# A recommender tower: the last group's layers in fp32r halves, and another order of ids, tables and weights in the opening

**Profile.** How to read it: one execution, slowest core, us unless ns; L and a number is a source line. 1 busy time by engine, 2 the same in 40 slices (tenths; PEclk the granted TensorE clock), 3 DMA queues, 4 the chain that set the end, 5 groups by cost and what they waited for, 6 DMA issues and landing times.

```text
span 377.6 us, 7583 instructions
## 1 busy us (share of the span) xinstructions
PE 348.2 (92%) x3152; PEld 344.1 (91%) x3152; DVE 238.3 (63%) x207; ACT 158.8 (42%) x270; POOL 254.7 (67%) x277
## 2 busy tenths in 40 slices
PE   0557797999999999999999999999999999999997
PEld 0556687999999999999999999999999999999986
DVE  3599839882499436981499346963599148945321
ACT  2666965234352344225253344334333425235411
POOL 4777777757775777757774777777777777775210
PEclk9989999999999999999999999999999999999999
DMA  8999545535533642425433542544443542547010
GB/s 178 282 250 278 165 146 102 103 95 172 102 75 93 190 94 71 96 69 182 97 68 91 193 90 66 101 132 137 99 89 98 176 94 69 111 107 213 23 23 1
DMA packets 60501, 45.50 MB, mean 120 GB/s; under 512 B 47468, under 2 KB 52782, under 8 KB 59444
## 3 DMA queue, kind: packets, MB, share of 16 engines
q1 hardware_dynamic: 50733, 27.12, 28.3%
q0 software_dynamic: 8768, 17.45, 18.2%
q10 hardware_dynamic: 967, 0.46, 0.9%
HBM read 39.61 MB, written 5.20 MB: 119 GB/s over the span
## 4 chain that ended last, share of the span: by engine, by line
PE 83%; DMA 6%; issue 3%; DVE 3%; POOL 2%; SPq 2%; ACT 1%; DVEq 0%; ACTq 0%
PE ps_g L442 34%; PE ps_g L486 21%; PE ps_t L455 7%; PE ps_m L505 5%; PE ps_m L506 5%; PE ps_m L507 5%; DMA ids_by_table<-in_ids_t_dram 4%; PE ps_g L500 2%; POOL emb L407 2%; DMA emb<-in_tbl_dram,ids_all 2%; DVE table_low L718 1%; PE ps_t L559 1%; PE ps_g L568 1%; PE ps_m L559 1%; DMA gram_dram<-gram 1%
## 5 line engine op out<-in xcount | busy, mean ns | idle before, releaser
L407 POOL DMA_INDIRECT emb<-in_tbl_dram,ids_all x264 | 250.2, 948 | 94.9 <-issue 77.4
L658 DVE TENSOR_TENSOR onehot<-ids_by_table,ps_m 128x2048 fp32r<-128x2048 int32 x76 | 169.5, 2280 | 23.0 <-ACT h L878 13.1
L442 PE MATMUL ps_g<-onehot,table_high 125*128 125x256 f32 x608 | 149.5, 288 | 21.9 <-DVE table_low L718 18.2
L442 PE MATMUL ps_g<-onehot,table_low 125*128 125x256 f32 x608 | 145.4, 282 | 0.0
L442 PEld LDWEIGHTS ps_g<-onehot,table_high 125*128 125x128 f32 x608 | 116.7, 192 | 23.5 <-issue 22.0
L442 PEld LDWEIGHTS ps_g<-onehot,table_low 125*128 125x128 f32 x608 | 116.7, 192 | 0.0
L486 PE MATMUL ps_g<-featT 128*104 128x104 f32 x960 | 91.0, 255 | 2.8 <-ACT gram L852 1.6
L486 PEld LDWEIGHTS ps_g<-featT 128*104 128x104 f32 x960 | 89.5, 172 | 3.9 <-ACT gram L852 1.8
L852 ACT ACTIVATE gram<-ps_g 104x832 f32<-104x832 f32 x60 | 51.7, 863 | 41.1 <-PE ps_g L486 37.5
L806 ACT ACTIVATE featT<-ps_g 128x512 f32<-128x512 f32 (+1 forms) x40 | 23.0, 576 | 69.7 <-PE ps_g L442 68.5
L455 PE MATMUL ps_t<-ident,emb 128*128 128x128 f32 x264 | 40.8, 273 | 0.7 <-DVE featT L670 0.4
(11 more groups left out here) (62 smaller groups left out, 253.2 us busy)
## 6 DMA issues: line engine op xcount, KB each, us to landing
gram_dram<-gram SPq DMA_DIRECT2D x60, 84.5 KB
ids_by_table<-in_ids_t_dram SPq DMA_DIRECT2D x4, 1152.0 KB
table_raw<-in_tbl_dram SPq DMA_DIRECT2D x10, 448.0 KB
emb<-in_tbl_dram,ids_all POOLq DMA_INDIRECT x264
ids_by_table<-in_ids_t_dram SPq DMA_DIRECT2D x3, 1280.0 KB
ids_by_table<-in_ids_t_dram SPq DMA_DIRECT2D x1, 1024.0 KB
w_raw<-in_W_top_dram SPq DMA_DIRECT2D x1, 1024.0 KB, 28.1
w_last<-in_W_top_dram SPq DMA_DIRECT2D x1, 1024.0 KB, 6.6
```

The costliest lines, as they stand in the source:

```text
L407: pool.indirect_dma_start(out=emb[:, slot, k, :], out_offset=None, in_=tables[GATHERED_TABLES[f]][:, :], in_offset=bass.IndirectOffsetOnAx ...
L442: last = nc.tensor.matmul(onehot_rows(q, i, 1), part[:, table, k * DIM:(k + 1) * DIM], onehot[0:OH_PARTS, n % ONEHOT_BUFS, k, :], start=(k ...
L658: nc.vector.tensor_tensor(onehot[:, n % ONEHOT_BUFS, :, :], ids_by_table[:, first_table(q) + i, :].unsqueeze(1).to_broadcast(shape), ps_ro ...
```

**Timings so far.**

- median of 3 runs: 377.7 us (377.7 to 377.76)
- the profiled execution's own time: 379.8 us
- its span in the profile: 377.6 us
- TensorE (PE) busy: 348.2 us, 92%
- GpSimd (POOL) busy: 254.7 us, 67%
- VectorE (DVE) busy: 238.3 us, 63%
- ScalarE (ACT) busy: 158.8 us, 42%
- chain that ended last: PE 83%, DMA 6%, issue 3%, DVE 3%, POOL 2%

**Computes.**

```python
e = jnp.stack([tbl_0[ids[:, 0]], ..., tbl_25[ids[:, 25]]], axis=1)      # 2048 x 26 x 128
combined = jnp.concatenate([r_dense_features[:, None, :], e], axis=1)   # 2048 x 27 x 128
interactions = jnp.einsum('bfd,bgd->bfg', combined, combined)
z = interactions[:, iu, ju]                                             # 351 pairs, f < g
h = jnp.concatenate([z, r_dense_features], axis=1)                      # 479
h = jnp.maximum(h @ W_top1 + b_top1, 0.0)                               # 512
h = jnp.maximum(h @ W_top2 + b_top2, 0.0)                               # 256
y = h @ W_top3                                                          # 1
```

**Change tried.** It has four parts. (1) In the last group the layers run over both tiles at once, in fp32r halves with the weights that are there; the loads of `w1_last` and `w2_last` go away, and the second tile's pairs are asked for k-tile by k-tile on three queues, and split by k-tile. (2) The ids of group 0 are loaded as ten rows, one for each table, cast to fp32r and spread over the partitions by TensorE into PSUM, where VectorE reads them. (3) Group 0 looks up tables 8 and 9 first, with the raw table in one fp32 product instead of two fp32r ones, so that they need no split in the opening; their split follows later in group 0. (4) The weights' splits move from group 0 into group 1, between its one-hots on VectorE and between its copies on ScalarE.

```diff
-EARLY_TABLES = 3
-EARLY_IDS = 2
+LATE_TABLES = 2
+N_SPLIT = N_ONEHOT - LATE_TABLES
+def table_of(q, i):
+    return (N_SPLIT + i) % N_ONEHOT if q == 0 else first_table(q) + i
...
+        def late_table(n):
+            table, part = N_SPLIT + n // 2, table_halves[n % 2]
+            return (ps_m[1][0:OH_PARTS, :], table_raw[:, table, part], table_high[:, table, part],
+                    table_low[:, table, part])
...
@@ sync
             for i in range(N_ONEHOT):
-                if i == EARLY_TABLES:
-                    sp.dma_start(*group_ids(0, EARLY_IDS, N_ONEHOT)).then_inc(group_ids_loaded, 16)
-                src = tables[ONEHOT_TABLES[i]].rearrange("(p k) d -> p (k d)", k=OH_ROWS)
+                table = table_of(0, i)
+                src = tables[ONEHOT_TABLES[table]].rearrange("(p k) d -> p (k d)", k=OH_ROWS)
...
-            sp.wait_ge(onehot_used, ONEHOTS_AT[GROUPS])
-            sp.dma_start(w1_last[:, :, :], weights[0][0]).then_inc(last_weights_loaded, 16)
-            sp.dma_start(w2_last[:, :, :], weights[1][0]).then_inc(last_weights_loaded, 16)
...
-            for move in KT_BLOCKS[0]:
-                sp.dma_start(*last_block(*move)).then_inc(last_x1_packed[1][0], 16)
+            for kt in range(PAIR_KT):
+                sp.dma_start(*last_block(*KT_BLOCKS[kt][0])).then_inc(last_x1_packed[1][kt], 16)
...
@@ tensor
+            def spread_ids(i):
+                table = table_of(0, i)
+                nc.tensor.matmul(ps_m[i % 2][:, 0:GCOLS], ident_r[:, table:table + 1].to_broadcast([N_ONEHOT, 128]),
+                                 ids_cast[:, :], start=True, stop=True).then_inc(ids_spread, 1)
...
                 for k in range(OH_ROWS):
+                    dims = slice(k * DIM, (k + 1) * DIM)
+                    if q == 0 and i < LATE_TABLES:
+                        last = nc.tensor.matmul(onehot_rows(q, i, 1), table_raw[:, table, dims], rows[:, k, :].bitcast(fp32),
+                                                start=(k == 0), stop=(k == OH_ROWS - 1))
+                        continue
...
+                if q == 0 and i + 3 < ONEHOTS[0]:
+                    pe.wait_ge(onehot_made, n + 2)
+                    spread_ids(i + 3)
...
+            def last_layer1(kt):
+                n = KT_ROWS[kt]
+                for m in range(M1):
+                    w = slice(m * 128, (m + 1) * 128)
+                    last = split_products(last_h1_banks[m], w1_high[0:n, kt, w], w1_low[0:n, kt, w],
+                                          x1_high[0:n, kt, :], x1_low[0:n, kt, :], kt == PAIR_KT, kt == PAIR_KT - 1)
+                    if kt == PAIR_KT - 1:
+                        last.then_inc(last_h1_made, 1)
...
             layer2(LAST - 1)
...
-            last_layer1(0, [PAIR_KT] + list(range(PAIR_KT)))
+            last_layer1(PAIR_KT)
             pe.wait_ge(last_gram_copied[0], CHUNKS)
             pe.wait_ge(last_gram_copied[1], CHUNKS)
-            for b in range(SLOTS):
-                last_layer3(b, b)
-            last_layer2(0)
-            last_layer1(1, [PAIR_KT])
...
-            last_layer1(1, range(PAIR_KT))
-            last_layer2(1)
...
+            last_layer3(0, 0)
+            last_layer3(0, 1).then_inc(y_made, 1)
+            for kt in range(PAIR_KT):
+                pe.wait_ge(last_x1_high, 1 + kt + 1)
+                pe.wait_ge(last_x1_low, 1 + kt + 1)
+                last_layer1(kt)
+            last_layer2()
...
@@ vector
-            make_onehot(0, 0)
-            for i in range(N_ONEHOT):
...
-                if i + 1 < N_ONEHOT:
-                    make_onehot(0, i + 1)
+            make_onehots(0, 0, LATE_TABLES + 1)
+            for i in range(N_SPLIT):
+                split_table(i)
+                if LATE_TABLES + 1 + i < N_ONEHOT:
+                    make_onehot(0, LATE_TABLES + 1 + i)
...
+                    for i in range(ONEHOT_BUFS, ONEHOTS[q]):
+                        make_onehot(q, i)
+                        if q == 1 and i - ONEHOT_BUFS < len(WEIGHT_PARTS) - 1:
+                            split_weights(i - ONEHOT_BUFS)
...
@@ scalar
-            act.dma_start(*group_ids(0, 0, EARLY_IDS)).then_inc(early_ids_loaded, 16)
+            act.dma_start(ids_by_table[0:N_ONEHOT, 0, :], ids_t[0:1, :].rearrange("o (i s) -> (o i) s", i=N_ONEHOT))\
+                .then_inc(first_ids_loaded, 16)
...
                 for i in range(ONEHOTS[q]):
-                    if q == 0 and EARLY_TABLES + i < N_ONEHOT:
-                        split_table(EARLY_TABLES + i)
+                    if q == 0 and i < N_SPLIT:
+                        split_table(i)
                     if q == 0 and i == N_ONEHOT - 1:
-                        split_weights(0)
-                        split_weights(1)
+                        split_late_table(0)
+                        split_late_table(1)
+                    if q == 1 and i % 2 == 0:
+                        split_weights(i // 2)
                     if i % 2 == 1 or i == ONEHOTS[q] - 1:
                         copy_products(q, i // 2)
                     for k in batches_after(q, i):
                         copy_transposes(q, k)
```

More of the change, by code:

```diff
@@ L161, in build @@
         row_id_int = sb("row_id_int", [128, OH_ROWS], i32)
+        row_id = sb("row_id", [128, OH_ROWS])
+        ident_r = sb("ident_r", [N_ONEHOT, N_ONEHOT], fp32r)
         x1 = sb("x1", [128, KT1, GCOLS])
+        with nc.sbuf_tensor("ids_cast", [N_ONEHOT, GCOLS], fp32r) as ids_cast:
+            pass
         x1_high = sb("x1_high", [128, KT1, GCOLS], fp32r)
@@ L199, in build @@
         row_ids_made = sem("row_ids_made")
+        row_ids_cast = sem("row_ids_cast")
         rows_placed = sem("rows_placed")
+        ids_casted = sem("ids_casted")
+        ids_spread = sem("ids_spread")
         setup_done = sem("setup_done")
@@ L230, in build @@
         y_copied = sem("y_copied")
-        last_weights_loaded = sem("last_weights_loaded")
         last_x1_packed = [[sem(f"last_x1_packed{b}_{kt}") for kt in range(PAIR_KT)] for b in range(SLOTS)]
+        last_x1_pool = [sem(f"last_x1_pool{kt}") for kt in range(PAIR_KT)]
+        last_x1_high = sem("last_x1_high")
+        last_x1_low = sem("last_x1_low")
         last_h1_made = sem("last_h1_made")
-        last_h1_even = sem("last_h1_even")
-        last_h1_odd = sem("last_h1_odd")
+        last_h1_high = sem("last_h1_high")
+        last_h1_low = sem("last_h1_low")
         last_h2_made = sem("last_h2_made")
-        last_h2_even = sem("last_h2_even")
-        last_h2_odd = sem("last_h2_odd")
+        last_h2_copied = [sem(f"last_h2_copied{m}") for m in range(M2)]
         out_stored = sem("out_stored")
@@ L293, in h_bank @@
             return ps_m[m % 2][:, 0:GCOLS]
-        last_h1_banks = [ps[:, 0:TILE] for ps in ps_t + ps_m]
-        last_h2_banks = [ps_g[1][:, m * CHUNK // 2, :] for m in range(M2)]
-        last_y = ps_g[0][:, 0, 0:2 * SLOTS]
+        last_h1_banks = [ps[:, 0:GCOLS] for ps in ps_t + ps_m]
+        last_h2_banks = [ps_g[1][:, m * CHUNK // 2:m * CHUNK // 2 + SLOTS, :].rearrange("p k n -> p (k n)")
+                         for m in range(M2)]
+        last_y_banks = [ps_g[0][:, b * CHUNK // 2, 0:2] for b in range(SLOTS)]
+        last_y = ps_g[0][:, 0:CHUNK:CHUNK // 2, 0:2].rearrange("p b u -> p u b")
         table_banks = [ps_g[1][0:OH_PARTS, h * CHUNK // 2:(h + 1) * CHUNK // 2, :].rearrange("p k n -> p (k n)")
@@ L305, in build, with late_weights @@
         WEIGHT_PARTS = [(0, k, k + 1) for k in range(KT1)] + [(1, k, k + 2) for k in range(0, M1, 2)]
-        def weight_bank(n):
+        N_LATE = 2 * LATE_TABLES + len(WEIGHT_PARTS)
+        def late_table(n):
+            table, part = N_SPLIT + n // 2, table_halves[n % 2]
+            return (ps_m[1][0:OH_PARTS, :], table_raw[:, table, part], table_high[:, table, part],
+                    table_low[:, table, part])
+        def late_weights(n):
             w, first, last = WEIGHT_PARTS[n]
-            return ps_m[n % 2][:, :].rearrange("p (k n) -> p k n", k=last - first)
+            _, raw, high, low = weights[w]
+            k = slice(first, last)
+            return (ps_m[1][:, :].rearrange("p (k n) -> p k n", k=last - first), raw[:, k, :], high[:, k, :],
+                    low[:, k, :])
         def group_ids(q, first, last):
@@ L419, in _ @@
             pool.wait_ge(last_gram_copied[1], CHUNKS)
-            for move in KT_BLOCKS[2]:
-                pool.dma_start(*last_block(*move)).then_inc(last_x1_packed[1][2], 16)
+            for kt in range(PAIR_KT):
+                pool.dma_start(*last_block(*KT_BLOCKS[kt][2])).then_inc(last_x1_pool[kt], 16)
         @block.tensor
         def _(pe):
+            def spread_ids(i):
+                table = table_of(0, i)
+                nc.tensor.matmul(ps_m[i % 2][:, 0:GCOLS], ident_r[:, table:table + 1].to_broadcast([N_ONEHOT, 128]),
+                                 ids_cast[:, :], start=True, stop=True).then_inc(ids_spread, 1)
             def onehot_product(q, i):
```

(177 more changed lines are left out.)

53 lines of the change are left out of this document (29 added, 24 removed).

**Predicted.** TensorE was taken as the limit from the first gram product on, VectorE before it. Opening -5.5, group 1 +8, group 0 -1 and tail -2 summed to about -0.5, so 377.2 us, range 371 to 381.

**After the run.** New time over old: 1.0163, so slower.

The changed kernel takes 383.67 us (median of 4, 383.06 to 384.99) against 377.7 us before: a ratio of 1.0163, 95% interval 1.0136 to 1.0190. It is slower by 1.6%, and above the range of the prediction.

The account below looks back on a forecast made before the run.

Parts of the forecast that it names:

- the price of group 1: Group 1's one-hots, after the weights' splits move there: stalls of 2 plus 5 us, with one-hots 5 and 6 about 8 lost.
- the chain of copies: Group 1, from a product's end: its copy, a transpose copy, two weight copies, subtraction and one-hot, about 5.2 us in all.
- the stalls ahead of one-hot products 7 and 8: Group 1: TensorE stalls 2 plus 5 us, having at most 2.9 and 0.4 us of work against about 5.2.
- the other outcome: Lower granted clock after the stalls: group 1 loses 10 us, pairs come late too, 380.5 us; slower overall had chance 0.38.
- The opening: Before the first gram product: ids spread by TensorE gain 5 to 6 us, less if the tables arrive no sooner.
- the first subtraction of a table: Opening, VectorE: can start near 15 us instead of 20.11, its table there at 14.01 and then split work on ScalarE.
- Group 0: The group that no longer splits weights: gives back about 1 us.
- The tail: Last layers, formerly 362.13 to 374.44: 72 products take 9.4 us, waits about 1; gain 2 us.
- the second tile's pairs: Tail: these pairs, now needed early, cost about 1 us in waits.

**Why the prediction was wrong.**

The prediction gave 377.2 us, with a range of 371 to 381, as a sum of an opening 5.5 us shorter, 8 us lost in group 1, 1 us given back in group 0 and a tail 2 us shorter. The kernel takes 383.67 us against 377.7. The step that failed is the price of group 1: 8 us of waiting, with the lower clock put at nothing; it lost 11.0 us, and 2.4 of them are the clock. Of the 6.5 us between forecast and measurement this term is 3.0; the opening, group 0, the tail and the later groups are each 0.4 to 0.8 us worse than in the sum, and about 1 us lies between the traces and the medians.

- **The main cause.** The weights' splits, moved into group 1 between the one-hots, make the kernel slower: moved alone into the kernel before they took it from 378.33 to 390.62 us, and put back into group 0 of the changed kernel they took it from 383.67 to 375.66 us. Group 1, from its first one-hot product to its first gram product, lasts 32.45 us instead of 21.42. Before one-hot 8 VectorE waits 5.35 us for ScalarE's half of a weight part, which ScalarE starts only after copies of products that TensorE has just ended; TensorE then waits 4.7 us for that one-hot. With the same subtractions two one-hots later the group lasts 23.16 us and the kernel takes 374.95 us, so it is the order of the work, not its amount.
- **The mechanism was predicted, its size was not.** The prediction had the chain of copies right (a product's copy, a transpose's, two of weights, a subtraction, a one-hot). It put the stalls ahead of one-hot products 7 and 8 at 2 and 5 us, measured 1.91 and 4.73, and the waiting in all at 8 us; with extra products on TensorE that kept the clock up, the group lost 8.6. The other 2.4 us, missed in the sum, are the clock. It fell to its lower level, 1.2 GHz, while product 7 ran, between 77 and 78 us, behind the first of these waits, and was still there in the second and in product 8, whose 16 matmuls took 3.57 us instead of 1.87. The prediction named the lower clock only as the other outcome, at 10 us in group 1 and 380.5 us in all; it was 11.0. The Trainium skill, "TensorE: Matmul & The Clock Gate", section "HAM oscillation — how this bites in real kernels", describes the like for a wait on DMA: the gap throttles TensorE, so the work behind it starts cold. The trace agrees in part: product 8, behind a wait of 4.73 us on VectorE, started at the lower level and lost 1.7 us, but the clock had fallen before that wait, in product 7.
- **The opening** came out near its forecast of 5.5 us, in part by luck: the first gram product came at 41.88 us instead of 46.97 in the trace of before that is typical (48.14 in the first, a longer one), 5.1 us earlier. The prediction had the first subtraction of a table start near 15 us instead of 20.11; its own terms, a table that is there at 14.01 and 1.06 and 0.55 us on ScalarE, give 15.6. It started at 13.31, since the table was there at 11.74. Against that, the two halves of a late table's split stand in ScalarE's order ahead of the last copy that the gram products need, so that this copy began at 41.16 us, while its product had ended near 40.6: by these rows an estimated 0.6 us. No run moved that split.
- **Group 0** gave back 0.3 us in the traced execution, not 1. TensorE waited there for the copies of gram products, which wait for stores to DRAM (4.46 us for ScalarE, 2.90 before the change), not for the weights' splits. Nor is the 0.3 us certain: two other kernels with the same group 0, the one with later subtractions and the one with extra products, took 18.72 and 18.57 us for it in their traces instead of 16.71; of that 1.6 us are one set of 32 gram products at the lower clock, 4.79 and 4.77 us instead of 3.18.
- **The tail** gained 1.5 us, not 2, and the term that was missed is not the wait for the second tile's pairs. That was forecast at 1 us; the pairs took 4.51 us to land, but TensorE had other products meanwhile and stood still for 0.15 us. From their first product to the end of the last, the last layers took 9.9 us instead of 12.3, with 10.4 forecast. But the last ReLU and the output products now come for both tiles behind them, and from there to the end the kernel needs 4.0 us instead of 3.2, which the sum didn't have.
- **Groups 1 to 7, from the gram products on**, took 0.8 us more, which the sum didn't have. With the weights' splits back in group 0 that stretch is as long (265.43 against 265.44 us), and the reason is open.

The terms add up: -5.1 - 0.3 + 11.0 + 0.8 - 1.5 = +5.0 us between the traces, 376.0 to 381.0. The medians differ by 6.0: the changed kernel's traced execution, 383.06 us, was the shortest of its four, and the traced one of before, 378.17, is longer than the median of 377.7.

Without the fault in group 1 the rest of the change is worth 2.7 to 3.4 us: 375.66 and 374.95 us, where the kernel before took 378.33 beside them.

**What to carry to other kernels.**

Work moved into a full stage is not priced by the idle time of its engines: each engine here went through its list in order, so look for the step whose input is made behind something that the step itself holds up, and put some distance between the two halves of a split that two engines share. When a stall of the busiest engine is sized, add the products that run at the lower clock around it.

**What was not expected of the hardware.**

The clock also fell in some executions in group 0, where TensorE waits for ScalarE, which waits for the gram's stores. The same 32 gram products took 3.18 us after a wait of 1.69 us in the changed kernel and 4.79 us after one of 2.10 us in the kernel that takes the weights' subtractions two one-hots later, with the same group 0; the timelines of TensorE in these two kernels, and the window of the second:

```profile
55.63 3.18 PE L528 MATMUL ps_g<-featT 128*104 128x104 f32 x32 [1.69 <-ACT gram L927]
```

```profile
55.65 4.79 PE L528 MATMUL ps_g<-featT 128*104 128x104 f32 x32 [2.10 <-ACT gram L927]
```

```profile
56.00:60.00 4.00, 4.00 (x28) 0.57 0.22 52
```

The second kernel's executions with a mean granted clock of 1.0 took 373.37 and 374.70 us, those with 0.995 took 375.20 and 376.06, so a part of its spread goes with the clock.

An fp32 product in one go isn't cheap beside two fp32r ones: in the opening the eight fp32 products of the second table (16 matmul rows in the trace) took 3.65 us, the sixteen fp32r ones of the third 2.06; the first table's fp32 products, right at the start, took 6.43, though the granted clock is at its higher level there too, 1.00 in every window of 1 us from 7 to 18 us; why isn't shown.
